# ScalarE's copies and gates four signs later in a feed-forward, and a first layer norm taken by halves

## The chip, the cores and the metric

The kernel is one launch on one core of one Trainium2 chip, written by hand for five engines: PE is TensorE, DVE is VectorE, ACT is ScalarE, POOL is GpSimd, SP is SyncE, which here only issues DMAs. The metric is the device time of an execution in microseconds (us). Engines meet at semaphores: an instruction adds to one when it is done, and `wait_ge` on another engine holds everything behind it in that engine's program.

## The reference, cut to what matters

Input x is 2 x 512 tokens of 512 values, all float32. Four layers follow each other, each added to x behind a layer norm of its own:

```python
x = x + attention(layernorm(x), wq, bq, wk, bk, wv, bv)   # 32 query heads, 8 key heads of 16, rope
x = x + ffn(layernorm(x), w1, w2, w3)                      # below
x = x + state_space(layernorm(x), ...)                     # conv, selective scan, gate
x = x + mixture(layernorm(x), ...)                         # low-rank experts, top 2 of 16
# ffn: weights w1, w2 (1376 x 512), w3 (512 x 1376)
dq = nf4(w): per block of 64 values, divide by the largest magnitude, round to the nearest of 16 codes, multiply again
h = silu(x @ dq1.T) * (x @ dq2.T);  out = h @ dq3.T
```

The change touches the start of the first layer (layer norm, then q, k, v) and the feed-forward of the second.

## The kernel before, in words

**Order of the work.** Each engine has its program written out. Tokens are eight tiles of 128 (`NT`), four (`TS_`) in each half of x, which is also the batch entry.

**The start.** SP loads the constants (line 391: identity, rope tables, exponent of the reciprocal root), the first half of x (393), the weights of q, k, v and their bias (394, 395), the second half of x (396), and then feed-forward weights. DVE waits for the constants, casts the identity (478), fills V1 and two rows of QT (479 to 482), and calls `layernorm(0)`: `statistics` of both halves (453 to 458), then `normalise` of all eight tiles (468). POOL makes the reciprocal roots, one operation for each half (896). PE turns each normalised tile (`transpose_ln`, 1215) into bank 6 or 7, ACT copies it to XNT (`evac_ln`, 1008). Only when all eight are turned do the products of q, k, v follow (1230), tile by tile into two banks each for even and for odd tiles: the products of tile i wait until rope has read tile i-2 (`rope_read`) and ACT has copied its value part (`v_done`, line 1016). DVE's `rope(i)` (490 to 503) is followed by `prepare(0)` and `first_tile` behind tile 1 and by the parts of `w3_prepare` (512 to 525) behind tiles 3 to 7. POOL's `stack` of the attention's first group waits for rope of the first four tiles. Behind the ropes the attention begins: PE turns stacks (1249), multiplies (1258), DVE takes row maxima (566). During it ACT and POOL round the first units of feed-forward weights.

**The feed-forward.** The rounding to 16 codes is a sum of 15 steps: for each of the 15 edges between codes, the sign of (value - edge) times half a step. A unit is 128 rows of w1 and w2 (`W12`, 11 of them, `h` = 0 to 10) or a pair of column groups of w3 (`W3`, 6 of them). Three units are rounded during the attention, the 14 of `LATE` here, in 210 steps (`LATE_STEPS`): `ORDER` interleaves two units, so that a unit of 15 edges ends every 15 steps; `LAST[unit]` is the step of its last edge. ACT's `mark(t)` writes the signs of step t (line 1073) into one of `NMARK` = 4 buffers; it waits until DVE has done edge t-4, which read that buffer. DVE's `edge(t)` multiplies and adds (632, 635, 640). One step behind the last edge of a unit DVE scales its codes (651, or 671 for w3), PE turns them (1331, or 1342), and ACT copies them out of PSUM (1108, or 1123). PE then makes the gate and up products of that unit, first batch entry, then second (1372), ACT applies Silu to each gate (1117), DVE multiplies with the up part (677). With enough units done, PE makes an output part of a token tile (`out_part`, 1357) and DVE adds it to x (684). `prepare` (536 to 542) and `scaled` (617) of later units lie between DVE's edges.

**Where ACT's and DVE's side jobs stand.** `plan()` counts out, in steps of 1.55 us, when each could be done, and keeps step numbers in `AT`. For a `W12` unit with `LAST` = L they come out as L+4 for the copy ("evac"), L+10 and L+14 for the two products of DVE ("hidden"). DVE does `hidden` when t + 1 equals `AT`, so behind edge `AT`-1. ACT's loop (1126 to 1141) runs over the same t: it issues `mark(t)`, then the copies whose `AT` is t, then the Silus whose `AT` is t+1. `evac_early` are copies of w3 rounded during the attention. The output parts of `Y_RANGES` number 1 read column groups 4 to 7 of w3 and need their copies (`w3_ev` at 8); the part (1, 0) is the first job behind unit (W3, 3).

Of the kernel before, what the change touches and what calls it, by code (L numbers as in the profile page):

```python
# [23 lines left out]
NT = NB * S // P  # L24
TS_ = S // P
# [3 lines left out]
H, KV, HD = 32, 8, 16  # L29
REP = H // KV  # L30
# [4 lines left out]
KROWS = PARTS * HD  # L35
# [141 lines left out]
def build(nc, x, cst, wqkv, bqkv, w1, w2, w3, w_in, conv, wx, lnw, wdt, acol, w_out, base_w, base_b, lora_a, lora_b, out):  # L177
    ctx = ExitStack()
    with ctx:
# [208 lines left out]

        @block.sync
        def _(sp):  # L390
            sp.dma_start(C, cst).then_inc(ld_const, 16)
            xv = x.rearrange("(i p) e -> p i e", p=P)
            sp.dma_start(X[:, 0:TS_, :], xv[:, 0:TS_, :]).then_inc(ld_x[0], 16)
            sp.dma_start(WQ, wqkv.rearrange("(c p) n -> p c n", p=P)).then_inc(ld_qkv, 16)
            sp.dma_start(BQ, bqkv.broadcast_to([P, 768])).then_inc(ld_qkv, 16)
            sp.dma_start(X[:, TS_:NT, :], xv[:, TS_:NT, :]).then_inc(ld_x[1], 16)
            def load_w12(h):
                n = ht_rows(h)
                sp.dma_start(WR[0:n, h % RING, 0, :], w1[h * P:h * P + n, :]).then_inc(ld_w12[h % RING], 16)
                sp.dma_start(WR[0:n, h % RING, 1, :], w2[h * P:h * P + n, :]).then_inc(ld_w12[h % RING], 16)  # L400

            load_w12(0)
            sp.dma_start(W3F.rearrange("p (j n) -> p j n", j=2),
                         w3.rearrange("(j p r) h -> p j (r h)", p=P, r=2)).then_inc(ld_w3, 16)

            for h in range(1, RING):
                load_w12(h)
            for g in range(NG):
                sp.wait_ge(mt_ev, g + 1)
                for m in range(2):  # L410
                    for j in range(REP):
                        sp.dma_start(QT[KROWS + m:KROWS + m + 1, g % 4, j, :],
                                     MTS[REP * m + j:REP * m + j + 1, g % 2, :]).then_inc(ld_rows, 16)
            for h in range(RING, NH):
                sp.wait_ge(dq_done, 2 * (h - RING + 1))
                load_w12(h)
            sp.wait_ge(dq_done, 2 * NH)
            sp.wait_ge(w3_tr, NH)
            sp.dma_start(CP, conv.rearrange("(c p) n -> p c n", p=P)).then_inc(ld_scan, 16)
            sp.dma_start(WI, w_in.rearrange("(c p) n -> p c n", p=P)).then_inc(ld_wi, 16)  # L420
            sp.dma_start(WX, wx.rearrange("(c p) n -> p c n", p=P)).then_inc(ld_scan, 16)
            sp.dma_start(AC, acol).then_inc(ld_scan, 16)
            sp.dma_start(LW, lnw).then_inc(ld_scan, 16)
            sp.dma_start(WD, wdt).then_inc(ld_scan, 16)
            sp.wait_ge(y_done, UNITS // NS // 2)
            sp.dma_start(WO, w_out.rearrange("(c p) n -> p c n", p=P)).then_inc(ld_wo, 16)
            sp.wait_ge(g_done, UNITS)
            sp.dma_start(BF, lora_b.rearrange("(c p) n -> p c n", p=P)).then_inc(ld_moe, 16)
            sp.dma_start(BW, base_w.rearrange("(c p) n -> p c n", p=P)).then_inc(ld_moe, 16)
            sp.dma_start(LA, lora_a.rearrange("(c p) n -> p c n", p=P)).then_inc(ld_moe, 16)  # L430
            sp.dma_start(BB, base_b.broadcast_to([P, E])).then_inc(ld_moe, 16)
            ov = out.rearrange("(i p) e -> p i e", p=P)
            for i in range(NT):
                sp.wait_ge(out_done, i + 1)
                sp.dma_start(ov[:, i, :], X[:, i, :]).then_inc(st_out, 16)
            sp.wait_ge(st_out, 16 * NT)

        @block.vector
        def _(dve):
            own = Steps(dve, dve_step)  # L440

            def statistics(k, half):

                tiles = range(TS_ * half, TS_ * half + TS_)
                if k == 0:
                    dve.wait_ge(ld_x[half], 16)
                else:
                    dve.wait_ge((None, x_attn, x_ffn, x_scan)[k],
                                (None, KV * (half + 1), (NR - 1) * NT + TS_ * (half + 1), TS_ * (half + 1))[k])
                if k:  # L450
                    dve.wait_ge(ln_xn, NT * k)
                for i in tiles:
                    n = own.step(V.bn_stats(ST6[:, i, :], X[:, i, :]))
                for i in tiles:
                    own.wait(n - TS_ + 1 + i % TS_)
                    m = own.step(V.bn_aggr(MV[:, i, :], ST6[:, i, :]))
                own.wait(m)
                V.tensor_scalar(VARE[:, tiles[0]:tiles[0] + TS_], MV[:, tiles[0]:tiles[0] + TS_, 1], 1e-5, None,  # L458
                                ALU.add).then_inc(ln_var, 1)

            def normalise(k, tiles=range(NT)):

                for i in tiles:
                    if i % TS_ == 0:
                        dve.wait_ge(ln_rstd, 2 * k + i // TS_ + 1)
                    if NT * k + i >= 2:
                        dve.wait_ge(ln_tr, NT * k + i - 1)
                    V.tensor_scalar(XN[:, i % 2, :], X[:, i, :], MV[:, i, 0:1], RSTD[:, i:i + 1],
                                    ALU.subtract, ALU.mult).then_inc(ln_xn, 1)

            def layernorm(k):
                for half in range(2):
                    statistics(k, half)
                normalise(k)


            dve.wait_ge(ld_const, 16)
            V.tensor_copy(identb, ident).then_inc(init_done, 1)
            V.memset(V1, 0.0).then_inc(init_done, 1)
            dve.wait_ge(init_done, 2)  # L480
            V.memset(V1[:, :, :, HD:HD + 1], 1.0).then_inc(init_done, 1)
            V.memset(QT[KROWS:KROWS + 2, :, REP, :], 1.0).then_inc(init_done, 1)
            layernorm(0)

            def rope(i):
                base = (i % 2) * 2 * BANK
# [64 lines left out]

            for i in range(NT):
                rope(i)
                if i == 1:
                    prepare(0)
                    first_tile()
                if i >= 3:
                    w3_prepare(i - 3)
# [443 lines left out]
        def _(act):  # L1002
            own = Steps(act, act_step)

            def evac_ln(k):
                for i in range(NT):
                    act.wait_ge(ln_tr, NT * k + i + 1)
                    A.activation(XNT[:, :, i * P:i * P + P], bank(6 + i % 2).rearrange("p (c t) -> p c t", c=EC), ACT.Copy)\  # L1008
                     .then_inc(ln_ev, 1)

            evac_ln(0)
            act.wait_ge(init_done, 4)
            for i in range(NT):
                act.wait_ge(rope_read, i + 1)
                base = (i % 2) * 2 * BANK + QK
                A.activation(V1[:, i, :, 0:HD], psum[:, base:base + KV * HD].rearrange("p (k d) -> p k d", d=HD), ACT.Copy)\
                 .then_inc(v_done, 1)
# [105 lines left out]
                A.activation(DQ3[0:m, p, :].rearrange("p (j q r) -> p j r q", j=2, r=2),  # L1123
                             bank(p % 2)[0:m].rearrange("p (j r q) -> p j r q", j=2, r=2), ACT.Copy).then_inc(w3_ev, 1)

            for t in range(2, max(AT.values()) + 1):
                if t < LATE_STEPS:
                    mark(t)
                for u, (m, k) in enumerate([(W12, 0)] + LATE):
                    if t == AT["evac", (m, k)] and m == W12:  # L1130
                        evac_w12(k)
                    if t == AT["evac", (m, k)] and m == W3:
                        for p in PAIRS[k]:
                            evac_w3(p)
                for h in range(NH):
                    if t == AT.get(("evac_early", h)):
                        for p in W3_EARLY_AFTER[h]:
                            evac_w3(p)
                    for b in range(NB):
                        if t == AT["hidden", h, b] - 1:  # L1140
                            silu(h, b)

            evac_ln(2)
# [64 lines left out]
        def _(pe):  # L1208
# [7 lines left out]
                    mm.then_inc(ln_tr, 1)  # L1216

            pe.wait_ge(ld_const, 16)
            transpose_ln(0)

            pe.wait_ge(ld_qkv, 32)
            for i in range(NT):
                pe.wait_ge(ln_ev, i + 1)
                if i >= 2:
                    pe.wait_ge(rope_read, i - 1)
                    pe.wait_ge(v_done, i - 1)
                for a, n in ((0, BANK), (BANK, 768 - BANK)):
                    o_ = psum[:, (i % 2) * 2 * BANK + a:(i % 2) * 2 * BANK + a + n]
                    for c in range(EC):
                        mm = T.matmul(o_, XNT[:, c, i * P:i * P + P], WQ[:, c, a:a + n], start=(c == 0), stop=(c == EC - 1))  # L1230
                mm.then_inc(qkv_done, 1)

            used = {"mt": 0, "qt": 0, "et": 0}

# [314 lines left out]
```

## Time and profile before

| | us |
|---|---|
| median of 3 runs | 1545.12 (1543.31 to 1546.68) |
| the profiled execution, its own time | 1545.77 |
| its span, first to last instruction | 1544.0 |

| engine | busy, us | share of the span | instructions |
|---|---|---|---|
| PE | 1260.4 | 82% | 3960 |
| DVE | 1170.4 | 76% | 1540 |
| ACT | 754.3 | 49% | 926 |
| POOL | 557.5 | 36% | 566 |

How to read it: busy shares are means over stages with different limits. The start runs from 0 to about 77 us, the attention to about 361, the feed-forward to about 733, the state-space layer to about 1394, the mixture to the end. A view in order of time gives for each group of instructions its start and its length in us, engine, line and operation, what it writes and reads, how many, and in brackets how long the engine had been idle before it and what ended that. Instructions of a group overlap a little. A wait for several semaphores is put down to the one that came last. Matmuls are pipelined and their ends are modelled; one float32 matmul of the program shows as two records. PEclk is the clock of TensorE that was granted, as a part of 2.4 GHz.

### The profile page before, as it was taken

To read this page: it belongs to the slowest core of one execution; us is meant where nothing else is said; L and a number is where in the kernel's file an instruction comes from. 1 tells how busy PE (TensorE), PEld (TensorE's weight loads), DVE (VectorE), ACT (ScalarE), POOL (GpSimd) and SP (SyncE) were. 2 spreads that over 40 slices of the span, in tenths; PEclk is the share of its full clock that TensorE was granted. 3 is DMA by queue.
4 is the path that set the end of the run, shared out by engine and by line. 5 is a ranking of instruction groups with operands and counts; after the bars stand their busy time and mean duration, and the time that the engine had idled before them with its cause. 6 is when DMAs were issued, how large, how long until landed. Compare 5 with 4: busy or idle time off the path is not lost.

```text
span 1544.0 us, 13237 instructions
## 1 busy us (share of the span) xinstructions
PE 1260.4 (82%) x3960; PEld 519.7 (34%) x3960; DVE 1170.4 (76%) x1540; ACT 754.3 (49%) x926; POOL 557.5 (36%) x566
## 2 busy tenths in 40 slices
PE   5778888877568788797999778778778778788998
PEld 3433333323233333333444222222222222234644
DVE  5978888858988989876333599999999999933311
ACT  1148888887776878761211354444444444400100
POOL 0276665631000000000000057877877877820000
PEclk9959999999788899899999778998998998999799
DMA  6000000000000000003000000000010000020000
GB/s 238 1 1 2 1 2 1 2 2 14 14 27 14 14 11 0 1 1 123 0 0 0 0 1 0 1 0 1 0 55 0 1 0 1 0 93 0 1 28 27
DMA packets 16741, 26.21 MB, mean 17 GB/s; under 512 B 7488, under 2 KB 7744, under 8 KB 15904
## 3 DMA queue, kind: packets, MB, share of 16 engines
q1 hardware_dynamic: 16672, 25.37, 4.7%
q8 instruction: 33, 0.54, 0.1%
q14 instruction: 36, 0.29, 0.1%
HBM read 23.13 MB, written 2.10 MB: 16 GB/s over the span
## 4 chain that ended last, share of the span: by engine, by line
PE 44%; DVE 18%; POOL 15%; issue 15%; ACT 5%; DMA 1%; POOLq 0%; DVEq 0%; SPq 0%; ACTq 0%
POOL arena L997 15%; PE psum L1372 11%; PE psum L1407 7%; PE psum L1507 4%; DVE arena L789 3%; DVE arena L635 3%; DVE arena L566 3%; PE psum L1453 3%; PE psum L1258 3%; PE psum L1287 2%; PE psum L1468 2%; PE psum L1357 2%; PE psum L1276 2%; PE psum L1215 1%; PE psum L1230 1%
## 5 line engine op out<-in xcount | busy, mean ns | idle before, releaser
L1453 PE MATMUL psum<-arena 128*128 128x512 f32 x512 | 307.9, 685 | 93.6 <-POOL arena L997 93.2
L997 POOL TENSOR_TENSOR arena<-arena 128x512 f32<-128x512 f32 x256 | 328.9, 1290 | 87.3 <-DVE arena L789 86.9
L789 DVE TENSOR_TENSOR_SCAN arena<-psum,arena 128x512 f32<-128x512 f32 x256 | 310.2, 1212 | 0.0
L1189 ACT ACTIVATE psum<-arena 128x512 f32<-128x512 f32 x256 | 176.9, 692 | 248.2 <-DVE arena L789 224.1
L1073 ACT ACTIVATE arena<-arena 128x1024 f32<-128x1024 f32 (+2 forms) x210 | 216.7, 1101 | 11.1 <-DVE arena L635 7.4
L635 DVE SCALAR_TENSOR_TENSOR arena<-arena 128x1024 f32<-128x1024 f32 (+2 forms) x182 | 207.1, 1190 | 10.4 <-ACT arena L1073 9.1
L566 DVE TENSOR_REDUCE arena<-psum 128x1 f32<-128x512 f32 x256 | 169.8, 685 | 41.7 <-PE psum L1258 39.4
L1372 PE MATMUL psum<-arena 128*128 128x512 f32 (+1 forms) x352 | 172.9, 654 | 8.6 <-ACT arena L1108 8.6
L1453 PEld LDWEIGHTS psum<-arena 128*128 128x128 f32 x512 | 92.6, 208 | 250.9 <-POOL arena L997 225.4
L782 DVE TENSOR_TENSOR arena<-arena,psum 128x512 f32<-128x512 f32 x256 | 169.4, 662 | 5.2 <-PE psum L1446 4.7
L896 POOL TENSOR_TENSOR arena<-arena 128x4 f32<-128x4 f32 x8 | 9.1, 1143 | 454.7 <-DVE arena L458 454.7
L1024 ACT ACTIVATE arena<-psum 128x1024 f32<-128x1024 f32 x128 | 126.2, 1021 | 39.8 <-PE psum L1276 39.7
L913 POOL TENSOR_TENSOR arena<-arena 128x1024 f32<-128x1024 f32 x42 | 98.8, 2352 | 107.5 <-ACT arena L1061 107.5
L1258 PE MATMUL psum<-arena 96*128 96x512 bf16 x256 | 104.4, 415 | 14.2 <-DVE arena L566 13.6
L1407 PE MATMUL psum<-arena 128*128 128x512 f32 x256 | 111.1, 592 | 0.8 <-ACT arena L1008 0.8
L1372 PEld LDWEIGHTS psum<-arena 128*128 128x128 f32 (+1 forms) x352 | 72.4, 209 | 103.5 <-issue 91.4
L1446 PE MATMUL psum<-arena 80*128 80x512 bf16 x256 | 105.7, 415 | 1.7 <-issue 1.4
L1276 PE MATMUL psum<-arena 98*128 98x512 bf16 x256 | 78.1, 389 | 16.5 <-ACT arena L1024 15.6
L1357 PE MATMUL psum<-arena 128*128 128x512 f32 (+1 forms) x176 | 80.3, 607 | 5.0 <-DVE arena L684 3.5
L976 POOL TENSOR_TENSOR arena<-arena 128x512 f32<-128x512 f32 x16 | 20.3, 1266 | 174.9 <-DVE arena L774 174.9
L1008 ACT ACTIVATE arena<-psum 128x512 f32<-128x512 f32 x32 | 19.1, 597 | 111.8 <-PE psum L1215 111.3
L737 DVE TENSOR_SCALAR arena<-psum,arena 128x1024 f32<-128x1024 f32 x8 | 10.7, 1343 | 78.2 <-PE psum L1407 78.2
(153 smaller groups left out, 1502.3 us busy)
## 6 DMA issues: line engine op xcount, KB each, us to landing
arena<-w SPq DMA_DIRECT2D x20, 256.0 KB, 3.4
arena<-w_in SPq DMA_DIRECT2D x1, 4096.0 KB, 13.0
arena<-w SPq DMA_DIRECT2D x1, 2752.0 KB, 18.1
arena<-x SPq DMA_DIRECT2D x2, 1024.0 KB, 9.0
arena<-arena SPq DMA_DIRECT2D x128, 1.0 KB, 1.7
arena<-w_out SPq DMA_DIRECT2D x1, 2048.0 KB, 8.9
arena<-lora_b SPq DMA_DIRECT2D x1, 2048.0 KB, 9.5
out<-arena SPq DMA_DIRECT2D x8, 256.0 KB, 2.0
```

Source lines behind the costliest of these rows:

```text
L566: V.tensor_reduce(MX[:, g % 2, t, j:j + 1], bank(n % 2), AXX, ALU.max, negate=True).then_inc(max_read, 1)
L635: V.scalar_tensor_tensor(acc, mark, step, acc, ALU.mult, ALU.add).then_inc(done, 2)
L782: V.tensor_tensor(DB[m % 3], DU[:, m // NS % 2, :], bank(m % 3), ALU.mult).then_inc(dbu_done, 1)
L789: V.tensor_tensor_scan(HS[m % 4], bank(3 + m % 3), DB[m % 3], 0.0, ALU.mult, ALU.add)\
L997: G_.tensor_tensor(G[:, m % GN, :], HS[m % 4], CR[:, m % NS, b * S:b * S + S], ALU.mult).then_inc(g_done, 1)
L1024: A.activation(PR[:, step % 3, 2 * q:2 * q + 2, :], bank(2 + 2 * q, 2).rearrange("p (j t) -> p j t", j=2), ACT.Exp, scale=HD ** -0.5)\
L1073: A.activation(like(MARK[:, t % NMARK], unit), src, ACT.Sign, scale=float(SIGNS[i][0]), bias=const("edge_bias", src.shape[0])[:, i:i + 1]) ...
L1189: A.activation(bank(3 + m % 3), D[:, k % 2, :], ACT.Exp, scale=AC[:, NS * (k // NB) + n:NS * (k // NB) + n + 1])\
L1258: T.matmul(bank(n % 2), QT[0:KROWS, g % 4, j, t * P:t * P + P], QT[0:KROWS, g % 4, REP, :], start=True, stop=True).then_inc(max_ps, 1)
L1372: mm = T.matmul(bank(2 + 2 * w + b)[0:n], DQT[:, h % 2, w, c, 0:n], XNT[:, c, b * S:b * S + S], start=(c == 0), stop=(c == EC - 1))
L1407: mm = T.matmul(bank(2 * half + b), WI[:, e, half * DI + c * P:half * DI + c * P + P], XNT[:, e, b * S:b * S + S], start=(e == 0), stop=(e ...
L1453: T.matmul(bank(6 + k % 2), ident, G[:, m % GN, :], start=(n == 0), stop=(n == NS - 1)).then_inc(ysum, 1)
```

## The change

It has two parts. In the feed-forward ACT's copies and Silus stand four signs later in its program; the marks' own order, DVE's program, `AT` and `NMARK` stay. At the start the first half of x is loaded ahead of the constants. DVE fills V1 and QT and takes the first half's statistics before it waits for the constants, casts the identity, normalises tiles 0 to 3, takes the second half's statistics, normalises tiles 4 and 5, and tiles 6 and 7 behind rope 0 and 1. PE turns tiles 0 to 3, then each of the products of tiles 0 to 3 is followed by a turn of tile 4 to 7. ACT copies tiles 0 to 4, then tile 5, 6 and 7 ahead of the value copies of tiles 0, 1 and 2.

```diff
@@ SP
-            sp.dma_start(C, cst).then_inc(ld_const, 16)
             xv = x.rearrange("(i p) e -> p i e", p=P)
             sp.dma_start(X[:, 0:TS_, :], xv[:, 0:TS_, :]).then_inc(ld_x[0], 16)
+            sp.dma_start(C, cst).then_inc(ld_const, 16)
@@ DVE
-            def layernorm(k):
-                for half in range(2):
-                    statistics(k, half)
-                normalise(k)
-
-
+            V.memset(V1, 0.0).then_inc(init_done, 1)
+            dve.wait_ge(init_done, 1)
+            V.memset(V1[:, :, :, HD:HD + 1], 1.0).then_inc(init_done, 1)
+            V.memset(QT[KROWS:KROWS + 2, :, REP, :], 1.0).then_inc(init_done, 1)
+            statistics(0, 0)
             dve.wait_ge(ld_const, 16)
             V.tensor_copy(identb, ident).then_inc(init_done, 1)
-            V.memset(V1, 0.0).then_inc(init_done, 1)
-            dve.wait_ge(init_done, 2)
-            V.memset(V1[:, :, :, HD:HD + 1], 1.0).then_inc(init_done, 1)
-            V.memset(QT[KROWS:KROWS + 2, :, REP, :], 1.0).then_inc(init_done, 1)
-            layernorm(0)
+            normalise(0, range(TS_))
+            statistics(0, 1)
+            normalise(0, (TS_, TS_ + 1))
...
             for i in range(NT):
                 rope(i)
+                if i < 2:
+                    normalise(0, (TS_ + 2 + i,))
@@ ACT
-            def evac_ln(k):
-                for i in range(NT):
+            def evac_ln(k, tiles=range(NT)):
+                for i in tiles:
...
-            evac_ln(0)
+            evac_ln(0, range(TS_ + 1))
             act.wait_ge(init_done, 4)
             for i in range(NT):
+                if i < TS_ - 1:
+                    evac_ln(0, (TS_ + 1 + i,))
                 act.wait_ge(rope_read, i + 1)
...
-            for t in range(2, max(AT.values()) + 1):
+            for t in range(2, max(AT.values()) + NMARK + 1):
                 if t < LATE_STEPS:
                     mark(t)
                 for u, (m, k) in enumerate([(W12, 0)] + LATE):
-                    if t == AT["evac", (m, k)] and m == W12:
+                    if t == AT["evac", (m, k)] + NMARK and m == W12:
                         evac_w12(k)
-                    if t == AT["evac", (m, k)] and m == W3:
+                    if t == AT["evac", (m, k)] + NMARK and m == W3:
                         for p in PAIRS[k]:
                             evac_w3(p)
                 for h in range(NH):
-                    if t == AT.get(("evac_early", h)):
+                    if t == AT.get(("evac_early", h), -NMARK) + NMARK:
                         for p in W3_EARLY_AFTER[h]:
                             evac_w3(p)
                     for b in range(NB):
-                        if t == AT["hidden", h, b] - 1:
+                        if t == AT["hidden", h, b] + NMARK - 1:
                             silu(h, b)
@@ PE
             pe.wait_ge(ld_const, 16)
-            transpose_ln(0)
-
+            transpose_ln(0, range(TS_))
             pe.wait_ge(ld_qkv, 32)
             for i in range(NT):
...
                 mm.then_inc(qkv_done, 1)
+                if i < TS_:
+                    transpose_ln(0, (TS_ + i,))
```

## Rows read from the trace of the kernel before

**Rows 1.** Busy time by stretch: us, PE, PEld, DVE, ACT, POOL, clock, DMA share, GB/s.

```profile
532.00:605.00 73.00, 61.72 (x144) 27.46 (x142) 65.22 (x72) 53.53 (x57) 0.00 (x0) 0.91 0.04 13
```

**Rows 2.** Waits, 376 to 699 us: who <- for whom, us in total, times, longest.

```profile
ACT arena L1117 <- PE psum L1372: 65.1, 22, 5.1
...
DVE arena L677 <- ACT arena L1117: 27.8, 18, 3.8
...
DVE arena L635 <- ACT arena L1073: 9.1, 21, 0.8
...
PE psum L1372 <- ACT arena L1108: 8.6, 11, 1.8
```

**Rows 3.** Order of time, 556 to 569 us, one unit: start, length, engine, line.

```profile
557.51 1.20 ACT L1108 ACTIVATE arena<-psum 128x512 f32<-128x512 f32 x2 [0.34 <-PE psum L1331]
...
558.10 3.49 DVE L635 SCALAR_TENSOR_TENSOR arena<-arena 128x1024 f32<-128x1024 f32 x3
558.60 5.30 ACT L1073 ACTIVATE arena<-arena 128x1024 f32<-128x1024 f32 x5
558.75 10.55 PE L1372 MATMUL psum<-arena 128*128 128x512 f32 x20 [0.69 <-ACT arena L1108]
...
567.62 0.60 ACT L1117 ACTIVATE arena<-psum 128x512 f32<-128x512 f32 x1 [3.72 <-PE psum L1372]
```

**Rows 4.** Order of time, DVE, around the gate products of the unit before.

```profile
544.10 0.69 DVE L677 TENSOR_TENSOR arena<-arena,psum 128x512 f32<-128x512 f32 x1 [2.76 <-ACT arena L1117]
...
550.97 0.69 DVE L677 TENSOR_TENSOR arena<-arena,psum 128x512 f32<-128x512 f32 x1 [1.15 <-ACT arena L1117]
552.06 2.36 DVE L635 SCALAR_TENSOR_TENSOR arena<-arena 128x1024 f32<-128x1024 f32 x2 [0.41 <-ACT arena L1073]
```

**Rows 5.** Order of time, the unit with the longest first half: DVE, PE, ACT.

```profile
459.10 3.66 DVE L635 SCALAR_TENSOR_TENSOR arena<-arena 128x1024 f32<-128x1024 f32 x3
...
460.47 17.07 PE L1372 MATMUL psum<-arena 128*128 128x512 f32 x32 [0.69 <-ACT arena L1108]
...
470.71 0.60 ACT L1117 ACTIVATE arena<-psum 128x512 f32<-128x512 f32 x1 [5.10 <-PE psum L1372]
```

**Rows 6.** Order of time, 374 to 386 us, the first unit: PE and DVE.

```profile
376.91 9.28 PE L1372 MATMUL psum<-arena 128*128 128x512 f32 x21 [1.82 <-ACT arena L1108]
377.45 8.51 DVE L640 SCALAR_TENSOR_TENSOR arena<-arena 128x512 f32<-128x512 f32 x14
```

**Rows 7.** Order of time, 604 to 618 us, behind unit (W3, 3): PE and DVE.

```profile
607.03 11.17 PE L1357 MATMUL psum<-arena 128*128 128x512 f32 x22 [0.77 <-issue]
...
612.61 0.68 DVE L684 TENSOR_TENSOR arena<-arena,psum 128x512 f32<-128x512 f32 x1
```

**Rows 8.** Busy time by stretch, columns as in rows 1: at the start, and in a unit.

```profile
16.00:18.00 2.00, 0.00 (x0) 0.00 (x0) 1.97 (x8) 0.00 (x0) 0.00 (x0) 1.00 1.02 429
...
559.00:560.00 1.00, 1.00 (x2) 0.48 (x2) 1.00 (x2) 1.00 (x2) 0.00 (x0) 0.50 0.72 258
```

**Rows 9.** The start: landing of x's two loads, then order of time, all engines.

```profile
DMA to landing us min/median/max: 5.7/9.0/12.4
...
7.94 2.47 DVE L453 BATCH_NORM_STATS2 arena<-arena 128x6 f32<-128x512 f32 x4
...
11.05 1.01 POOL L896 TENSOR_TENSOR arena<-arena 128x4 f32<-128x4 f32 x1 [10.61 <-DVE arena L458]
...
18.73 5.21 PE L1215 MATMUL psum<-arena 128*128 128x128 f32 x24 [18.73 <-DVE arena L468]
...
22.57 0.60 ACT L1008 ACTIVATE arena<-psum 128x512 f32<-128x512 f32 x1 [0.26 <-PE psum L1215]
...
30.55 0.97 DVE L490 TENSOR_TENSOR psum<-psum,arena 128x768 f32<-128x768 f32 x1 [6.02 <-PE psum L1230]
...
33.20 0.28 ACT L1016 ACTIVATE arena<-psum 128x128 f32<-128x128 f32 x1 [7.22 <-DVE arena L499]
...
52.36 0.95 DVE L490 TENSOR_TENSOR psum<-psum,arena 128x768 f32<-128x768 f32 x1
```

## The prediction

> **What bounds the kernel now.** One core runs four layers one after the other, so a microsecond matters only in the stage where it lies. I read the chain that ended last first, to see which engines it passes in each stage. The change touches two: the start (normalise, then q, k, v) and the feed-forward. There DVE is the busiest engine, 65.2 of 73 us in a middle stretch [rows 1], and the two other engines are full of waits. The waits of that stage come next [rows 2]: DVE's gate products (line 677) wait 27.8 us for ACT's Silu, those Silus wait 65.1 us for TensorE, and DVE's edges (line 635) wait 9.1 us for ACT's signs. The last of the rows matters most: 11 times TensorE's gate and up products (line 1372) wait for ACT's copy (line 1108) and nothing else.
>
> One unit in order of time [rows 3] shows the ring. DVE scales the codes and TensorE turns them. ACT copies them at 557.51, 1.20 us for both, and the products start 0.04 us after the copies' end, at 558.75. The Silu starts when the first half is done (567.62), and DVE's gate product follows it. The second half always runs at full speed, so the second gate product comes 6.87 us after the first (544.10 and 550.97 in the unit before); DVE, with 0.6 us of product and four edges, gets there earlier and waits, there 1.15 us [rows 4]. So the second gate product is set by the start of the products, and that start by the copy.
>
> **The copies, four signs later.** A sign can run at most four edges ahead of DVE, because it reuses the buffer of four signs before. Call L the last edge index of a unit. The copy now stands behind sign L+4, which needs edge L: long done, and so ACT waits for TensorE there, hardly at all [rows 3]. With the change it stands behind sign L+8, which needs edge L+4. In the unit of [rows 3] that edge ends at 558.10 + 2×1.14 = 560.38, the edges being three in 3.49 us less one overlap. Sign L+8 follows 0.06 later and takes 1.04 (a fifth of 5.30, without its overlap), the copies 1.20, the start 0.05: 562.75 instead of 558.75, **4.0 us later**. Nothing covers it: the second gate product comes later by all of it. Done for all ten units after the first: 4.0 three times; 3.65 twice; about 3.35 four times, where the turn itself had been slow, as in [rows 5] (edge L+4 ends at 459.10 + 2.4 = 461.5, start 463.85, was 460.47); 3.1 in the last, narrower unit. **Sum +35.8 us.**
>
> **The first unit** [rows 6]. Its copy stands behind sign 6, which needs edge 2. The 14 half edges take 8.51 us, so edge 2 ends 4 half edges in, at 379.85; sign, copies and start (2.35) make 382.2 for 376.91, +5.3. TensorE has then idled 7 us instead of 1.8, and its first half, 7.1 us now, at full clock, should start slow like all the others: +1.7. **+7.0 us.**
>
> **The Silus, four signs later.** The first Silu waits for TensorE anyway. The second comes behind sign L+17, which needs the edge just ahead of DVE's gate product: product 0.6, four edges 4.6, sign 1.1 make 6.3 us after the first gate product began, against 6.17 for TensorE: +0.1 in eleven units, **+1.1**. In return ACT never stands at a Silu with signs owed: DVE's wait of 0.41 just after a second gate product [rows 4] goes. Those behind first ones are no gain, since the second waits for TensorE. From the timeline I count 5.0 us behind the ten units and 1.2 in the first: **-6.2**, of the 9.1 in [rows 2] and 0.5 at line 632.
>
> **The w3 unit (W3, 3).** Its first output part needs the two copies of this unit. It starts at 607.03 and DVE adds it at 612.61 [rows 7]. The copies come 4 us later, so does the part; I take half a microsecond as DVE's slack: **+3.5**. The earlier w3 unit's parts need older copies, and behind the last sign the copies of the tail find TensorE with the part (1, 7) to do, 3.4 us, which covers them: 0. If that cover is short, 1 to 2 us.
>
> **The clock.** In this stage the granted clock falls to 0.50 (1.2 GHz) between units; at 559 to 560 us, in the middle of the first products, it is there [rows 8]. First halves take 8.9 us [rows 3] to 10.2 us ([rows 5]: products from 460.47, Silu at 470.71), 9.06 by my count on the mean of ten, against 6.87 at full clock. With 4 us more of idleness behind the turn, the five with the shortest ones go to the mean or over: **+3**; bounds 0 and 11.8, that is ten times (10.24 - 9.06).
>
> Feed-forward: 35.8 + 7.0 + 1.1 - 6.2 + 3.5 + 3.0 = **+44.2 us**.
>
> **The start.** Moved on SP's queue: the first half of x ahead of the constants; the other loads keep their place. x took 5.7 us to land from 1.18 [rows 9]; from 0.74 it lands at about 6.3. The constants are needed by 9.3 and were 2.3 us on their own; if they land with x (6.9) it costs nothing. DVE's fills (1.76 twice, some gaps) run before x comes, instead of ahead of the statistics at 7.94. Statistics to rstd are 7.94 to 12.06, 4.1 us, the identity's cast beside it: normalise at 10.45, first transpose 0.7 later at 11.15 instead of 18.73. Four tiles take 3.8 us (18.73 to the copy at 22.57): q, k, v of tile 0 run 15.0 to 20.2, where they ended at 30.55. **10.3 us are won there.** Then it is given back. Four turns of 0.64 stand between products, +2.6. And ACT's order puts the copy of tile 5+i ahead of the value copy i, which TensorE awaits two tiles on: after each of the turns of tiles 5, 6 and 7 it waits 0.60 + 0.28 + handing over, 0.95 to 1.0, +2.9 (the value copy is the 0.28, [rows 9]). The second half of x lands at 15.1 as before, its rstd is there at 19.45, so tile 4 is just in time. Two normalises (0.55 each) enter DVE's program behind ropes 0 and 1, where DVE waits for TensorE: 0. So products of tile 4 end at 46.45, when rope 4 can start; it started at 52.36, since DVE had 3.4 us of rope and 2.9 of w3 reduction per tile. **-5.9, taken as -6.0**, and from here DVE has the same work as before. Bounds: -10.3, if the give-back is hidden, and 0, if the attention stage swallows it. GpSimd's stacking starts with rope 3, also earlier; I expect the attention to inherit the shift.
>
> At the first transposes the granted clock is full though TensorE has not worked at all: 1.00 at 16 to 18 us [rows 8]. I therefore cost the earlier transposes at full clock. The Trainium skill (TensorE: Matmul & The Clock Gate, Part 1: The HAM clock gate) says that half clock is the default and that sustained activity lifts it. By that rule sixteen transposes at double time and a slow first part of the products would cost an estimated 3 us of the gain, and the sum would end at 1587; the trace differs at this place, and it decides.
>
> **Sum:** 1545.8 (the profiled execution's own time; its span is 1544.0) + 44.2 - 6.0 = **1584.0**. That execution stands 0.65 us over the median of the three runs, 1545.12.
>
> **The rivals.**
> - *The copy's delay is covered and the waits go* (the other side). If the products do not start later, ACT's standing still is what is removed: -6.2 and -6.0 give 1533.6; if the 27.8 us went too, 1506. For it: 65.1 us of ACT's waiting look like the thing to remove. Against: line 1372 waits for line 1108 all 11 times [rows 2]. It decides when the copy's delay is under (6.2 + 6.0)/11 = 1.1 us per unit; I count 3.1 to 5.3. Chance 0.06.
> - *The clock takes more*: each first half goes to 10.24, +11.8 instead of 3, and the first unit another 1.4: 1594. For it the longer idle time, against it that all ten start slow already. Chance 0.14.
> - *Only the start's gain is off*: it is swallowed in attention, or TensorE's waits for value copies are longer: 1590; or DVE's reductions get out of GpSimd's way and it is -9: 1581. Chance 0.15 together.
> - *The copies' delay is about half*, if ACT is less than four signs ahead and the sign's buffer is not what it waits for: 44.2 - 18 = 26, 1566. Chance 0.06.
> - *The two parts cancel*: the feed-forward loses only the 6 us that the start wins, within 0.2%; it would take a delay of 1.1 us per unit. Chance 0.03.
>
> The forecast as it stands has 0.56. The range holds it with its size errors (first clock term 0 to 11.8, start -10 to 0, delays 3 to 4): 1568 to 1595. Faster by over 0.2% (3.1 us, about what a measurement of this kernel can tell) 0.06, within it 0.03, slower 0.91.
>
> **What the profile would show.** Right: first transpose near 11 us, rope 4 near 46.5, the first row maximum about 6 us earlier. Line 1372 waits some 4.7 us behind each turn instead of 0.69; line 1108 no longer waits for line 1331; line 677 waits about 3 to 5 us per unit more, some 65 us in sum; line 635's wait for line 1073 is near zero; a unit lasts about 27.6 us, not 24.15. Wrong: products still starting under 1.5 us after the turn, or DVE busy over 90% of the stage.

## The result and the profile after

The changed kernel takes 1581.14 us (median of 4 runs, 1578.50 to 1581.44) against 1544.47 us: ratio 1.0232, 95% interval 1.0214 to 1.025. That is 36.7 us slower; 1584.0 had been forecast, with 1568 to 1595 as the range. The profiled execution is the fastest of the four, 1578.50 us with a span of 1576.7.

First the waits of the feed-forward, 367 to 723 us, beside [rows 2]. The lines are those of the changed kernel: 1109 is the copy (1108 before), 1118 the Silu (1117), 1074 the sign (1073), 676 DVE's gate product (677), 1374 TensorE's products (1372).

```profile
DVE arena L676 <- ACT arena L1118: 73.7, 21, 7.5
ACT arena L1074 <- DVE arena L634: 58.4, 43, 4.0
...
PE psum L1374 <- ACT arena L1109: 48.4, 11, 7.1
ACT arena L1118 <- PE psum L1374: 38.5, 13, 5.2
```

TensorE's 11 waits for the copy went from 8.6 to 48.4 us, DVE's at the gate product from 27.8 to 73.7 us. ACT's wait for TensorE did fall, from 65.1 to 38.5 us; in its place ACT waits 58.4 us for DVE's edges. The line of DVE's edges waiting for signs, 9.1 us before, is gone. ACT waits less for late work and more for its own buffers, and the late work is later.

One unit in order of time, all engines, beside [rows 3] (unit 6 in both):

```profile
568.50 0.68 DVE L650 TENSOR_TENSOR arena<-arena 128x512 f32<-128x512 f32 x1
568.80 1.09 PE L1333 MATMUL psum<-arena 128*128 128x128 f32 x7
569.31 0.69 DVE L631 TENSOR_SCALAR arena<-arena 128x1024 f32<-128x1024 f32 x1
569.92 3.49 DVE L634 SCALAR_TENSOR_TENSOR arena<-arena 128x1024 f32<-128x1024 f32 x3
570.04 3.42 ACT L1074 ACTIVATE arena<-arena 128x1024 f32<-128x1024 f32 x3 [0.88 <-DVE arena L631]
...
573.37 1.06 ACT L1109 ACTIVATE arena<-psum 128x512 f32<-128x512 f32 x2
574.32 1.15 ACT L1074 ACTIVATE arena<-arena 128x1024 f32<-128x1024 f32 x1
574.48 10.98 PE L1374 MATMUL psum<-arena 128*128 128x512 f32 x21 [4.59 <-ACT arena L1109]
...
583.36 0.60 ACT L1118 ACTIVATE arena<-psum 128x512 f32<-128x512 f32 x1 [2.44 <-PE psum L1374]
583.98 0.69 DVE L676 TENSOR_TENSOR arena<-arena,psum 128x512 f32<-128x512 f32 x1 [3.12 <-ACT arena L1118]
```

TensorE has turned the unit at 569.89, and its result lies there until 573.37, while ACT makes three signs one by one, each when DVE has freed a buffer. The products start 5.17 us after the unit's first edge (569.31), where it had been 1.26. After the second gate product of the same unit DVE goes on at once; [rows 4] had 0.41 us of waiting there:

```profile
590.97 0.69 DVE L676 TENSOR_TENSOR arena<-arena,psum 128x512 f32<-128x512 f32 x1 [1.76 <-ACT arena L1118]
591.58 2.35 DVE L634 SCALAR_TENSOR_TENSOR arena<-arena 128x1024 f32<-128x1024 f32 x2
592.83 1.15 ACT L1074 ACTIVATE arena<-arena 128x1024 f32<-128x1024 f32 x1 [1.89 <-DVE arena L634]
```

The first unit, beside [rows 6], and the output part behind (W3, 3), beside [rows 7]:

```profile
372.98 1.07 ACT L1109 ACTIVATE arena<-psum 128x512 f32<-128x512 f32 x2
...
374.10 12.18 PE L1374 MATMUL psum<-arena 128*128 128x512 f32 x21 [7.06 <-ACT arena L1109]
...
384.80 0.69 DVE L676 TENSOR_TENSOR arena<-arena,psum 128x512 f32<-128x512 f32 x1 [6.89 <-ACT arena L1118]
...
628.55 1.10 ACT L1124 ACTIVATE arena<-psum 128x512 f32<-128x512 f32 x2
...
629.75 6.78 PE L1359 MATMUL psum<-arena 128*128 128x512 f32 x12 [4.68 <-issue]
...
634.85 0.69 DVE L683 TENSOR_TENSOR arena<-arena,psum 128x512 f32<-128x512 f32 x1 [3.35 <-PE psum L1359]
```

The start, in order of time, beside [rows 9]:

```profile
6.45 2.47 DVE L453 BATCH_NORM_STATS2 arena<-arena 128x6 f32<-128x512 f32 x4 [0.98 <-DMA arena<-x]
...
9.56 1.01 POOL L895 TENSOR_TENSOR arena<-arena 128x4 f32<-128x4 f32 x1 [9.12 <-DVE arena L458]
...
11.29 1.94 PE L1216 MATMUL psum<-arena 128*128 128x128 f32 x8 [11.29 <-DVE arena L468]
...
20.62 0.96 DVE L487 TENSOR_TENSOR psum<-psum,arena 128x768 f32<-128x768 f32 x1
...
26.66 0.60 ACT L1007 ACTIVATE arena<-psum 128x512 f32<-128x512 f32 x1 [5.07 <-PE psum L1216]
27.16 0.27 ACT L1017 ACTIVATE arena<-psum 128x128 f32<-128x128 f32 x1
27.57 3.67 PE L1230 MATMUL psum<-arena 128*128 128x512 f32 x8 [1.01 <-ACT arena L1017]
...
46.57 0.97 DVE L487 TENSOR_TENSOR psum<-psum,arena 128x768 f32<-128x768 f32 x1 [0.37 <-PE psum L1230]
```

The first transposes start at 11.29 (18.73 before), rope 0 at 20.62 (30.55), rope 4 at 46.57 (52.36). In between ACT copies the turned tile 5 before the value part of tile 0, and TensorE waits 1.01 us for that.

### The profile page after: what moved, and what is told of

Read it like the earlier page. It is cut to its first block, busy times and chain, and to the rows that moved or that the text cites. A ratio compares the mean times of both kernels' runs of the same rounds, so it can differ in the third digit from the quotient of the medians.

```text
span 1576.7 us, 13237 instructions
## 1 busy us (share of the span) xinstructions
PE 1261.6 (80%) x3960; PEld 520.7 (33%) x3960; DVE 1168.3 (74%) x1540; ACT 763.2 (48%) x926; POOL 556.9 (35%) x566
## 4 chain that ended last, share of the span: by engine, by line
PE 40%; DVE 19%; issue 16%; POOL 15%; ACT 8%; DMA 1%; SPq 1%; POOLq 0%; DVEq 0%; ACTq 0%
POOL arena L996 15%; PE psum L1374 8%; PE psum L1409 7%; PE psum L1455 4%; DVE arena L634 4%; PE psum L1509 3%; ACT arena L1074 3%; DVE arena L565 3%; DVE arena L788 2%; PE psum L1260 2%; PE psum L1359 2%; PE psum L1289 2%; PE psum L1470 2%; PE psum L1230 1%; PE psum L1278 1%
## 5 line engine op out<-in xcount | busy, mean ns | idle before, releaser
L1074 ACT ACTIVATE arena<-arena 128x1024 f32<-128x1024 f32 (+2 forms) x210 | 228.1, 1109 | 78.4 <-DVE arena L634 61.2
L1374 PE MATMUL psum<-arena 128*128 128x512 f32 (+1 forms) x352 | 176.1, 664 | 48.4 <-ACT arena L1109 48.4
L1359 PE MATMUL psum<-arena 128*128 128x512 f32 (+1 forms) x176 | 82.0, 618 | 8.8 <-issue 5.4
L676 DVE TENSOR_TENSOR arena<-arena,psum 128x512 f32<-128x512 f32 (+1 forms) x22 | 15.1, 687 | 76.7 <-ACT arena L1118 76.7
```

The lines of the kernel that those rows point to most:

```text
L1074: A.activation(like(MARK[:, t % NMARK], unit), src, ACT.Sign, scale=float(SIGNS[i][0]), bias=const("edge_bias", src.shape[0])[:, i:i + 1]) ...
L1374: mm = T.matmul(bank(2 + 2 * w + b)[0:n], DQT[:, h % 2, w, c, 0:n], XNT[:, c, b * S:b * S + S], start=(c == 0), stop=(c == EC - 1))
```

## The experiments

Eleven more kernels were measured, in three sets: the first four, then `silu4`, `copy2`, `five` and `silu2`, then `silu1`, `value_first` and `value_silu2`. The kernel before took 1543.25, 1544.57 and 1543.94 us in them, so that a comparison across sets is good to about 1.3 us. "The start alone" takes 1538.28 us, and the kernels that hold its start are read against it. The table is worked out from the view in order of time, unit by unit.

**The two parts apart.** `start_only` has the change's start and takes the shift out of the feed-forward; `ffn_only` is the reverse, the start of before with the change's ACT loop.

```diff
# start_only, against the changed kernel: every "+ NMARK" of the loop goes
-                    if t == AT["evac", (m, k)] + NMARK and m == W12:
+                    if t == AT["evac", (m, k)] + 0 and m == W12:
...
-                        if t == AT["hidden", h, b] + NMARK - 1:
+                        if t == AT["hidden", h, b] + 0 - 1:
```

> The start as in the change, the feed-forward as before. Theory A (the copies' delay costs all of the loss, the start wins): the first feed-forward edge comes about 8 us earlier than in the kernel before and nothing else moves, 1544.5 - 8 = 1536.5 us (1535 to 1539). Rival B (the start's gain is lost by the end, the loss of the feed-forward is smaller than read): 1542 to 1545.

> The feed-forward as in the change, the start as before. Theory A: what the change costs without the start's 8 us, 1581.1 + 8 = 1589 us (1586 to 1591). Rival B: 1581 to 1584.

Measured: `start_only` 1538.28 us (0.9964, interval 0.995 to 0.9979), `ffn_only` 1584.74 us (1.0265, 1.0248 to 1.0282), against 1543.25 for the kernel before. The parts are -5.0 and +41.5 us; they add up to +36.5, and the change is +36.7. A's numbers were off by 2 and by 4 us: I had taken the 8 us by which the first edge came earlier in one execution for the start's gain. Nine executions with the same program up to there have their first edge between 367.66 and 372.17 us, mean 369.6, and two with the old start have it at 375.30 and 375.72: 5.9 us on the mean, of which 5.7 are there at the first stack copy (76.68 to 70.99 us). The other 2.4 was scatter of the attention. For `ffn_only` B's numbers are nearer (0.7 us outside its range, 1.3 outside A's), but what B says, that the start's gain is lost by the end, does not hold for `start_only`.

**The Silus and the copies apart.** Both have the change's start. In `silu_only` the copies' conditions are at + 0 and the Silu's stays at + NMARK; in `copy_only` the other way round.

> The start as in the change, the Silus four signs later, the copies where they were. Theory A: the products start under 2 us after a unit's first edge as before, and DVE's waits of 0.4 us for signs behind the second gate product go: 5 to 6 us less than the start alone, 1531 us (1529 to 1533). Rival C (a Silu behind a sign that waits for DVE's edge holds up the gate product): more than the start alone, 1538 us or over.

> The start as in the change, the copies four signs later, the Silus where they were. Theory A: all of the copies' delay, and the waits for signs come back: 1581 + 5 = 1586 us (1583 to 1589), line 1374 starting 5.2 us after a unit's first edge. Rival C: below 1578 us, since the Silus no longer stand behind the signs.

Measured: `silu_only` 1549.24 us (1.0039, 1.0024 to 1.0053), `copy_only` 1590.11 us (1.03, 1.0282 to 1.0317). For the Silus alone theory A was wrong: not 7 us won but 11 lost. With the copies in their place the first half of the products is often done when DVE arrives, and then the Silu's own place counts. Two things were mixed in it, so I formed theory D and took them apart. `copy_only` came 4 us over my number and 1.1 over its range; rival C, below 1578, is excluded. TensorE's first halves took 95.0 us in its ten later units, 90.9 in the change (more on that below), and in two units the products started late, 6.43 and 5.44 us after the first edge, 1.5 us together.

**What a late Silu costs, and when.** `silu4` is `silu_only` with the four early w3 copies also four signs later, so that they stay behind the second Silu of their unit; `silu2` and `silu1` move Silus and early copies by two and by one. The copies of the late units stay in place in all three.

```diff
# silu4, silu2, silu1 against the changed kernel; s = 4, 2, 1
-                    if t == AT["evac", (m, k)] + NMARK and m == W12:
+                    if t == AT["evac", (m, k)] + 0 and m == W12:
...
-                    if t == AT.get(("evac_early", h), -NMARK) + NMARK:
+                    if t == AT.get(("evac_early", h), -9) + s:
...
-                        if t == AT["hidden", h, b] + NMARK - 1:
+                        if t == AT["hidden", h, b] + s - 1:
```

> As the start and Silus alone (1549), but with the four early w3 copies also four signs later, so that they stay behind the second Silu of their unit. Theory D (a Silu four signs later is tied to the end of DVE's edge just ahead of the gate product: sign 1.1, Silu 0.6, so DVE waits about 1.75 us at every gate product, also where TensorE was done): the 3.9 us of the second unit go, 1545 us (1543 to 1548), still 5 to 9 over the start alone (1538.3), with DVE's 22 waits at the gate product summing to about 40 us. Theory A as first put: 1531 to 1534.

> The start as in the change, copies where they were, Silus (and the early w3 copies) two signs later. Theory D: the sign ahead of the Silu needs an edge two earlier, so the Silu is no longer tied to DVE, and the waits of 0.4 us for signs go: 5 us under the start alone, 1533 us (1531 to 1536). If any shift of the Silus costs: 1539 or over.

> As silu2 with one sign instead of two. Theory D: one sign in store is enough to end DVE's waits of 0.4 us behind the gate products, 1534 us (1532 to 1537), the same as two. Rival: half of the gain over the start alone (1538.3), 1536.5.

Measured: `silu4` 1543.94 us (0.9999, 0.999 to 1.0009), `silu2` 1534.51 (0.993, 0.9914 to 0.9947), `silu1` 1535.08 (0.9941, 0.9925 to 0.9958). All three lie in D's ranges. The waits of the stage, 367 to 700 us, in `start_only`, then `silu4`, then `silu2`:

```profile
DVE arena L676 <- ACT arena L1118: 25.7, 16, 3.8
...
DVE arena L634 <- ACT arena L1074: 8.7, 20, 0.8
```

```profile
ACT arena L1074 <- DVE arena L634: 48.6, 35, 1.9
DVE arena L676 <- ACT arena L1118: 41.2, 22, 4.4
```

```profile
DVE arena L676 <- ACT arena L1118: 31.8, 18, 4.0
...
DVE arena L634 <- ACT arena L1074: 0.6, 2, 0.4
```

With four signs DVE waits at all 22 gate products and ACT 48.6 us for edges. DVE's waits for the product grew by 15.5 us over `start_only` and its waits for signs shrank from 8.7 to 1.0, +7.8 together; the two profiled executions are 7.1 us apart. With two signs the waits for signs are gone. With one they are 1.0 us in `silu1`, which is what tells D from the rival: the time alone, 1535.08, lies between 1534 and 1536.5.

Part of `silu4`'s cost is not the tie. ACT's load of the Silu's table, 1.28 us, stands just ahead of the first Silu in every kernel. In `start_only` it is over before TensorE is done. In `silu4` it follows the late sign (381.72 us), the first gate product waits for both, and it comes 13.38 us after the unit's first edge instead of 10.16. (`silu_only` also had the early w3 copies ahead of a Silu: the second gate product of its second unit came 10.78 us after the first, 6.99 in `silu4`.)

**What sets the copy's delay.** `copy2` has the copies of the late units two signs later instead of four (`+ 2` in both conditions). `five` is the change with a fifth sign buffer (`NMARK` = 5, the fifth where the first rounding accumulator of the attention lies, behind a wait for its last use) and a shift that stays at 4.

```diff
-        NMARK = 4
-        MARK = at(o, NMARK * 2 * E).rearrange("p (k n) -> p k n", k=NMARK); o += NMARK * 2 * E
+        NMARK = 5
+        MARKS = [at(o + 2 * E * k, 2 * E) for k in range(4)] + [at(39976, 2 * E)]; o += 4 * 2 * E
...
+                if t == 4:
+                    act.wait_ge(e_add, (EDGES_N - 1) * len(EARLY))
```

> As in the change, but the copies of the late units two signs later instead of four. Theory A (the buffer's wait sets the delay: the sign ahead of the copy needs edge L+2, which ends 0.6 us after the unit's first edge begins): the products start 2.9 us after that edge begins, not 5.2, 1555 us (1551 to 1558). Rival E (the signs' own 1.04 us each set the delay, half of it for half the shift): 1561 to 1565.

> The change as it is, with five sign buffers instead of four, the shift still four signs. Theory A: the sign ahead of the copy then needs edge L+3 instead of L+4, so the products start 4.0 us after the unit's first edge instead of 5.2, in eleven units and the w3 unit: 1581 - 13 = 1568 us (1565 to 1571). Rival E: no change, 1579 to 1582.

Measured: `copy2` 1554.61 us (1.0068, 1.0051 to 1.0084), `five` 1572.77 us (1.0177, 1.016 to 1.0194).

| kernel | products start, us after the unit's first edge (units 1 to 9) | first halves of units 1 to 10, sum, us | time, us |
|---|---|---|---|
| before | 1.26 to 1.98 | 90.6 | 1544.47 |
| `start_only` | 0.89 to 1.98 | 88.3 | 1538.28 |
| `copy2` | 2.89 to 2.91 | 93.4 | 1554.61 |
| `five` | 4.02 to 4.04 | 96.2 | 1572.77 |
| the change | 5.16 to 5.18 | 90.9 | 1581.14 |
| `copy_only` | 5.16 to 6.43 | 95.0 | 1590.11 |

The products start where theory A puts them, 2.9 and 4.0 us, and a fifth buffer alone brings them 1.14 us nearer, one edge of DVE. So it is the wait for the buffer, not the time of four signs; E's 1579 to 1582 for `five` is excluded. `five` missed A's range by 2 us, and the column of the first halves has the larger part of it: its first halves took 5.3 us more than the change's. In the w3 unit too the clock took the gain back: the output part started 1.1 us sooner but spent 5.2 us at half clock, 2.8 in the change, and was added 10.41 us after the first edge, 10.35 in the change. One of `five`'s first halves, from 543.58 to 553.52 us, in the granted clock (columns as in rows 1), and below it one of the changed kernel, from 683.98 to 692.72:

```profile
543.60:545.00 1.40, 1.40 (x2) 0.81 (x3) 1.40 (x3) 1.40 (x2) 0.00 (x0) 0.50 0.00 0
545.00:547.00 2.00, 2.00 (x3) 0.67 (x2) 2.00 (x3) 2.00 (x3) 0.00 (x0) 0.50 0.00 0
547.00:549.00 2.00, 2.00 (x4) 0.81 (x3) 1.18 (x2) 1.71 (x2) 0.00 (x0) 0.50 0.02 4
549.00:551.00 2.00, 2.00 (x6) 0.96 (x5) 0.00 (x0) 0.00 (x0) 0.00 (x0) 0.95 0.00 0
```

```profile
684.00:686.00 2.00, 2.00 (x3) 0.97 (x4) 2.00 (x3) 2.00 (x3) 0.00 (x0) 0.50 0.00 0
686.00:688.00 2.00, 2.00 (x5) 0.90 (x4) 1.45 (x2) 2.00 (x3) 0.00 (x0) 0.71 0.00 0
688.00:690.00 2.00, 2.00 (x6) 0.82 (x5) 0.00 (x0) 1.12 (x2) 0.00 (x0) 1.00 0.00 0
```

Both begin at 1.2 GHz; one is back at full clock after some 3 us, the other after over 5. TensorE had idled less ahead of it in `five` (3.37 us behind the turn) than in the change (4.59), so the length of this pause does not explain the difference. I have not shown what does.

**The start's give-back.** `value_first` is `start_only` with the two ACT lines of the start exchanged; `value_silu2` adds the Silu shift of `silu2`.

```diff
             for i in range(NT):
-                if i < TS_ - 1:
-                    evac_ln(0, (TS_ + 1 + i,))
                 act.wait_ge(rope_read, i + 1)
...
                  .then_inc(v_done, 1)
+                if i < TS_ - 1:
+                    evac_ln(0, (TS_ + 1 + i,))
```

> The start alone, with each value copy of tiles 0 to 2 ahead of the copy of the turned tile instead of behind it; feed-forward as before. Theory A: TensorE's three waits of about 1 us between products go, so rope 4 starts about 3 us earlier (near 43.5), the first stack copy 1 to 3 us earlier than 71.0, the time 1536 us (1534 to 1538). Rival: nothing, since DVE bounds the end of the start, 1538 to 1539, first stack copy at 71.0.

> Both: value copies first and Silus two signs later. Theory: the gains add up, 1532 us (1529 to 1534), faster than both kernels of the case.

Measured: `value_first` 1535.80 us (0.9948, 0.9932 to 0.9965), `value_silu2` 1530.26 us (0.9909, 0.9892 to 0.9925), both in their forecast ranges, the second the fastest of all, 14 us under the kernel before and 51 under the change. The start of `value_first` in order of time:

```profile
26.52 5.33 PE L1230 MATMUL psum<-arena 128*128 128x512 f32 x16
26.72 0.60 ACT L1007 ACTIVATE arena<-psum 128x512 f32<-128x512 f32 x1 [3.05 <-PE psum L1216]
28.88 0.28 ACT L1015 ACTIVATE arena<-psum 128x128 f32<-128x128 f32 x1 [1.56 <-DVE arena L496]
...
43.81 0.96 DVE L487 TENSOR_TENSOR psum<-psum,arena 128x768 f32<-128x768 f32 x1
```

The products of tile 2 follow the turn without a pause (26.52, was 27.57), rope 4 starts at 43.81 instead of 46.57, and the first stack copy at 68.1 instead of 71.0 us. The 2.9 us that the prediction had for these waits were real, and lay on the path.

## Why the prediction was right

The direction, the mechanism and the time were right, and most of the terms; one reading, of the clock at the start, was wrong and cost nothing. Each term is checked in the trace against its own row.

- *The copies, ten units:* forecast +35.8. The starts of the products, each from its unit's first edge, moved by 3.21, 3.19, 3.19, 3.55, 3.57, 3.91, 3.91, 3.19, 3.91 and 2.94 us: +34.6.
- *The first unit:* forecast +7.0, of it 5.3 for the start of the products and 1.7 for the clock. Start 6.44 us after the first edge for 1.19, as forecast; the first half took 10.07 us for 7.17. At its second gate product +8.2.
- *Silus tied to signs:* forecast +1.1. Second gate products of the ten units follow the first by 6.86 to 6.99 us, 0.7 more in sum than 6.87 each.
- *Waits for signs gone:* forecast -6.2. From the second gate product to the next unit's first edge each unit is 0.49 to 1.42 us shorter: -6.75.
- *(W3, 3):* forecast +3.5; its first output part is added 10.35 us after the unit's first edge, for 6.92: +3.4.
- *The clock:* forecast +3 with bounds 0 and 11.8; first halves 90.9 for 90.6 us: +0.3. This term was mis-sized, at its lower bound. I had the longer pause make the first half slower. Between these two kernels it does not. Over all thirteen the link is loose: eight with pauses of 0.7 us have sums of 88.3 to 90.9, five with longer ones have 90.2 to 96.2, and among these five the order is not that of the pauses.
- *The tail of the stage:* forecast 0. The last two output parts took 3.75 us at half clock, and 1.96 before at full clock, behind the same 2.49 us of idleness: +1.8.

These make 34.6 + 8.2 + 0.7 - 6.75 + 3.4 + 0.3 + 1.8 = 42.3 us; the earlier w3 unit is 0.2 shorter. From the first edge (line 632, now 631) to the first normalise of the next layer the stage lasted 399.29 us, and 357.22 before: +42.1. In medians `ffn_only` says +41.5; 44.2 had been forecast. That it came so near is in part luck: the clock of the ten units was 2.7 us too high, and the clock of the first unit (1.2) and of the tail (1.8) were too low by about as much.

- *The start:* forecast -6.0, rope 4 at 46.45, the first transpose at 11.15. Rope 4 started at 46.57, the first transpose at 11.29, and the start alone is worth 5.0 us in medians. The attention does inherit the shift. One step was wrong without cost: the second half of x landed at 15.5 instead of 15.1, and tile 4's turn began at 20.30, as TensorE came free.
- *The clock at the start.* Here the prediction read its row wrongly. It took the clock as full at the first transposes, from the 1.00 of [rows 8], and the view of the changed kernel prints the same:

```profile
10.00:12.00 2.00, 0.70 (x4) 0.73 (x5) 1.00 (x2) 0.00 (x0) 0.57 (x1) 1.00 0.93 290
12.00:14.00 2.00, 2.00 (x10) 1.56 (x9) 1.09 (x2) 1.20 (x2) 0.00 (x0) 1.00 1.04 404
```

But the first record of the clock in this trace stands at 14.7 us (22.9 in the kernel before), and for a stretch without a record the view prints 1.00. The instructions show the clock themselves. The first transposes (11.29 us, eight records in 1.94 us) start 0.21 us apart until 14.7 us; those of tile 5 start 0.11 us apart:

```profile
25.96 0.60 PE L1216 MATMUL psum<-arena 128*128 128x128 f32 x4
```

In the feed-forward of the kernel before, eight such records take 1.97 us where the granted clock is 0.50 (from 483.45 us) and 1.26 us where it is 1.00 (from 556.81). So TensorE began at half clock, 1.2 GHz, in the changed kernel, and in the kernel before as well (0.21 us apart from 18.73 us, 0.11 from 22.9). By the Trainium skill (TensorE: Matmul & The Clock Gate, Part 1: The HAM clock gate) half clock is the default and activity lifts it; the trace agrees. The sum did not suffer, because its 3.8 us for four tiles came from a row that was itself at half clock. The 3 us that the prediction would have taken off by that rule would have counted it twice.

What was too simple in the prediction did not show in its number. "The first Silu waits for TensorE anyway" holds only because the copies are late too: with the copies in place the same shift costs 5.7 us over the start alone (`silu4`; 4.3 if each is read against the kernel before of its own set) instead of the 5 that it seemed to give back. And the forecast of 65 us for DVE's waits at the gate product was low, 73.7; that of TensorE's waits behind the turn was high, 4.7 for 4.1 us on the mean of the ten.

## What to carry to other kernels

An engine that waits in its own program for late work is not to be helped by putting the wait later, if others wait for what comes behind it: ask first who waits for the instruction to be moved. Work that runs ahead through a ring of n buffers has a hard place in time: an instruction put behind the n-th element ahead is tied to the consumer's step, so a shift of one or two elements can win where a shift of n loses (here 1534.5 with two and 1543.9 with four, against 1538.3 with none). When two streams share an in-order engine, the short copy that frees a bank belongs ahead of the one that has to wait for the next result. And before a printed clock is believed, the length of a known instruction at that place is worth a look.

## What the runs showed of the hardware

The first half of a unit's products costs 7.17 to 10.24 us for the same instructions: 7.17 where the granted clock is 1.00 throughout (`start_only`, from 526.63 us), more by where it rises from 0.50. The sum over ten units moved between 88.3 and 96.2 us among kernels. That is 8 us, more than several of the effects measured here, and a kernel's placement can gain or lose it by accident. In these units the 7.17 us were seen only behind pauses of 0.7 us, but halves of 10.24 came behind a pause of 0.69 us (the kernel before) and of 4.59 us (`copy_only`) alike. The last output parts ran at either clock behind the same pause of 2.49 us, at 1.00 before and at 0.50 after. The attention, with the same program, brought the first edge of the next stage anywhere within 4.5 us from one kernel's profiled execution to another's. A good part of this goes with the clock: from the first stack copy to that edge the change took 296.7 us at a mean granted clock of 0.93, `silu2` 300.0 us at 0.91, and the other eleven lie between them, mostly in that order. What moves the clock is not shown. The start has the same scatter on a smaller scale: TensorE left half clock between 14.4 and 17.6 us in the kernels with the new start, and where it was latest (`silu2`) rope 4 began at 47.74 us instead of 46.6.
